# One written-out order of all steps for all engines, and VectorE's dependent waits moved to the next part of the step

**Profiler page.** One profiled execution on the slowest core, in us unless ns is written; L12 is line 12 of the kernel. 1 busy time (PEld: TensorE's weight loads), 2 busy tenths in 40 slices (PEclk: granted clock), 3 DMA queues, 4 the chain that ended last, 5 costly groups with the idle time before them and its releaser, 6 DMA issues.

```text
span 427.8 us, 6593 instructions
## 1 busy us (share of the span) xinstructions
PE 335.1 (78%) x1992; PEld 233.9 (55%) x1992; DVE 274.2 (64%) x1086; ACT 173.3 (41%) x544; POOL 105.6 (25%) x148
## 2 busy tenths in 40 slices
PE   1697798899989789988789977694785725997960
PEld 1354566567756556656556755473563613555850
DVE  2355876775488978798968786855957730435342
ACT  1234476676358544458644456511231100442000
POOL 3122122311020110163210152200053060000772
PEclk9999999999999999999997998689889875998995
DMA  7991390020000000000000004130000005373453
GB/s 270 344 388 50 110 379 29 2 76 2 0 2 0 3 0 2 0 24 19 6 0 2 0 4 138 54 110 0 2 2 20 2 1 128 110 286 99 123 133 89
DMA packets 17670, 32.16 MB, mean 75 GB/s; under 512 B 4313, under 2 KB 11092, under 8 KB 16996
## 3 DMA queue, kind: packets, MB, share of 16 engines
q1 hardware_dynamic: 15140, 28.51, 19.4%
q0 software_dynamic: 2496, 3.25, 3.1%
HBM read 26.62 MB, written 8.84 MB: 83 GB/s over the span
## 4 chain that ended last, share of the span: by engine, by line
PE 30%; DVE 28%; issue 11%; POOL 7%; ACT 6%; DMA 3%; another core or an unknown queue 2%; POOLq 0%; DVEq 0%; ACTq 0%; SPq 0%
PE psum L563 24%; PE psum L572 6%; POOL expert_rows L1587 3%; DVE region_t L1191 2%; DVE bn_stats L1094 2%; DVE region_t L1189 2%; ACT region_t L961 1%; POOL rstd L1549 1%; DVE x_residual L1517 1%; DVE smooth L1252 1%; DVE region_t L1180 1%; ACT region_t L959 1%; DMA expert_out<-region_h 1%; POOL region_b L1601 1%
## 5 line engine op out<-in xcount | busy, mean ns | idle before, releaser
L563 PE MATMUL psum<-region_h,region_b 128*128 128x256 f32 (+1 forms) x352 | 80.4, 364 | 3.0 <-DVE region_b L1501 2.4
L959 ACT ACTIVATE region_t<-region_t,neg_max 128x128 f32<-128x128 f32 x64 | 25.8, 404 | 96.6 <-DVE neg_max L1191 95.7
L563 PEld LDWEIGHTS psum<-region_h,region_b 128*128 128x128 f32 x352 | 55.5, 201 | 11.1 <-issue 4.4
L563 PE MATMUL psum<-region_c,region_h 128*128 128x512 f32 x128 | 60.6, 597 | 1.0 <-DVE w_folded_out L1155 0.9
L1561 POOL TENSOR_TENSOR q_chunk<-q_chunk,q_rope_tmp 128x256 f32<-128x256 f32 x32 | 23.5, 736 | 128.1 <-DVE q_chunk L1170 128.1
L572 PEld LDWEIGHTS psum<-consts,region_t 128*128 128x128 f32 x192 | 24.8, 147 | 38.8 <-issue 29.0
L572 PE MATMUL psum<-consts,region_t 128*128 128x128 f32 x192 | 33.7, 287 | 15.6 <-ACT region_t L907 12.4
L1587 POOL DMA_INDIRECT expert_rows<-h_moe,slot_scatter x32 | 33.0, 1031 | 19.0 <-DVE slot_scatter L1437 11.4
L563 PEld LDWEIGHTS psum<-region_c,region_h 128*128 128x128 f32 x128 | 23.7, 192 | 19.2 <-issue 16.6
L1189 DVE CUSTOM_DVE_ANT_0 region_t<-psum,consts 128x128 f32<-128x128 f32 x64 | 18.3, 285 | 22.4 <-PE psum L563 22.3
L1601 POOL DMA_INDIRECT region_b<-expert_out,slot_gather x20 | 20.6, 1029 | 46.6 <-DMA expert_out<-region_h 40.8
(11 more groups left out here) (190 smaller groups left out, 620.9 us busy)
## 6 DMA issues: line engine op xcount, KB each, us to landing
region_a<-in_experts_dram SPq DMA_DIRECT2D x17, 384.0 KB, 5.8
region_b<-in_experts_dram SPq DMA_DIRECT2D x10, 384.0 KB, 6.7
region_a<-in_fold_dram SPq DMA_DIRECT2D x3, 1152.0 KB, 13.0
expert_out<-region_h SPq DMA_DIRECT2D x8, 256.0 KB, 3.2
region_c<-in_experts_dram SPq DMA_DIRECT2D x5, 384.0 KB, 4.9
expert_rows<-region_g SPq DMA_DIRECT2D x10, 132.5 KB, 10.8
region_h<-expert_rows SPq DMA_DIRECT2D x5, 256.0 KB, 4.6
region_b<-in_fold_dram SPq DMA_DIRECT2D x1, 1152.0 KB, 16.2
```

What stands on the lines that cost most here:

```text
L563: return nc.tensor.matmul(out_, lhsT, rhs, start=first, stop=last)
L959: nc.scalar.activation(pr[:, 0:P], pr[:, 0:P], ACT.Exp, bias=nmax[:, hn, 0:1], scale=-1.0, accum_out=sums[:, hn, 0:1])
```

**Timings so far.**

- time, median of 3 runs: 427.54 us (427.19 to 433.61)
- the profiled execution's own time: 429.67 us
- its span, first to last instruction: 427.8 us
- mean granted TensorE clock: 0.929
- busy: PE, PEld, DVE, ACT, POOL: 335.1, 233.9, 274.2, 173.3, 105.6 us

**Task.**

```python
x = x + attn(layernorm(x))        # 16 heads; q and kv from low-rank latents (192, 64) with rmsnorm and rope,
                                  # causal softmax, heads folded back by w_o
x = x + xattn(layernorm(x), fside, ctx)
        # smooth_quant_linear(x, guw): per-feature scale s = sqrt(amax_x / amax_w), x/s and w*s,
        # per-row int8 rounding, matmul, scale back; silu(gate) * up; the same linear once more with ctx
x = x + ffn(layernorm(x))
        # router: sigmoid(x @ router.T) + bias; 8 groups of 4 experts, the best 3 groups by their top 2,
        # of those the top 4 of 32 experts; weights = scores / (sum + 1e-20) * 2.5
        # each expert takes at most 40 tokens, in order of arrival; silu(G) * U @ W_down, weighted, added back
        # and a shared expert: silu(x @ sg.T) * (x @ su.T) @ sd.T
```

**Patch.** It has three pieces. First, `link` on VectorE no longer waits. It returns the count, and a step's VectorE part (`perform`, now a generator) yields there. The wait is made at the step's next part, which is an item of its own in the list, written `x_back.0+2`, so other steps can stand between the two. Steps with one part wait at once, as before. Second, the rules of `plan()` up to the experts are replaced by a list written out in full, `ORDER`, which all engines walk. It holds the same 630 steps, and 257 further parts (VectorE's alone). The order differs from the one before in many small moves: nearly every step stands within one head of where it stood. Third, three pieces of VectorE arithmetic are shortened: the two `bn_stats` of a layer norm have one wait instead of two, the multiplication by 2.5 in `r_weights` and the comparison in `r_slots` each go into the instruction behind them. `x_back` begins on the first of its two banks without the second.

```diff
-CROSS_AND_ROUTE = (
-    ("x_stats", 0), ("x_norm", 2), ("x_T", 4), ("x_smooth", 2), ("x_scale", 1), ("x_back", 4),
...
+ORDER = """
...
+probsT.17 y_last.0 norm.20 rope.3.2 probsT.18 scores.21 norm.21 y_add.0 y_first.1 y_last.1 scores.22 y_add.1
+x_stats.0 x_stats.0+1 norm.22 norm.20+1 norm.21+1 q.2.3 x_norm.0 probsT.19 qT.3.2 scores.23 rope.2.3 pv.8 x_T.0
...
+PARTS = {"ln1_stats": 2, "x_stats": 2, "r_stats": 2, "latents": 2, "norm": 2, "wx": 3, "x_T": 2, "x_smooth": 3,
+         "x_back": 4, "x_round": 2, "x_gate": 4, "x_smooth2": 3, "x_back2": 3, "x_round2": 2, "x_mm2": 2,
+         "r_groups": 7, "r_best": 7, "r_choose": 5, "r_weights": 6, "r_slots": 5}
...
+def chain_of(step):
+    return ("chain", step[1]) if step[0] == "wx" or step[0][0:2] in ("x_", "r_") else step
...
                 ins.then_inc(sg["dve_chain"], 1)
-                dve.wait_ge(sg["dve_chain"], chain[0])
+                return chain[0]
+
+            def settle(token):
+
+                if token:
+                    dve.wait_ge(sg["dve_chain"], token)
 
             def ln_stats(tag, b):
                 for j in range(NJ):
-                    link(v.bn_stats(stats[:, j, :], xres[:, NJ * b + j, :]))
+                    last = v.bn_stats(stats[:, j, :], xres[:, NJ * b + j, :])
+                yield link(last)
...
                     dve.wait_ge(sg["exp_done"], hn + 1)
-                    link(v.reciprocal(rsum[:, hn, :], sums[:, hn, :]))
+                    yield link(v.reciprocal(rsum[:, hn, :], sums[:, hn, :]))
...
-                    link(v.tensor_scalar(ws_, ws_, 2.5, None, ALU.mult))
-
-                    v.tensor_tensor(h3[:, b % 2, :, W_WT:W_EX], wk,
-                                    ws_.rearrange("p (j o) -> p j o", o=1).broadcast_to([P, NJ, TOPK]), ALU.mult
-                                    ).then_inc(sg["weights_ready"], 1)
+                    v.scalar_tensor_tensor(h3[:, b % 2, :, W_WT:W_EX], wk, 2.5,
+                                           ws_.rearrange("p (j o) -> p j o", o=1).broadcast_to([P, NJ, TOPK]),
+                                           ALU.mult, ALU.mult).then_inc(sg["weights_ready"], 1)
...
+            owed, running = {}, {}
+            for step in steps:
+                if parts_of(step) == 1 and step[0] != "then" and chain_of(step) == step:
+                    for token in perform(step):
+                        settle(token)
+                    continue
+                name = step[1:-1] if step[0] == "then" else step
+                if step[0] != "then":
+                    running[name] = perform(step)
+                settle(owed.pop(chain_of(name), None))
+                owed[chain_of(name)] = next(running[name], None)
```

More of the change, by code:

```diff
@@ L77 @@
 NHOME = SLOTS_A + SLOTS_B + SLOTS_C
-CROSS_AND_ROUTE = (
-    ("x_stats", 0), ("x_norm", 2), ("x_T", 4), ("x_smooth", 2), ("x_scale", 1), ("x_back", 4),
-    ("x_qscale", 1), ("x_round", 2), ("x_qT", 4), ("x_mm", 3), ("x_tanh", 1), ("x_gate", 1), ("x_smooth2", 2),
-    ("x_scale2", 1), ("x_back2", 4), ("x_qscale2", 1), ("x_round2", 2), ("x_qT2", 4), ("x_mm2", 3),
-    ("r_stats", 1), ("r_norm", 2), ("r_T", 4), ("r_logit", 3), ("r_groups", 1), ("r_best", 0),
-    ("r_choose", 1), ("r_weights", 2), ("r_pos", 4), ("r_slots", 1)) + tuple((f"scatter{i}", 4) for i in range(NJ * TOPK))
@@ new lines @@
+norm.27 norm.26+1 pv.11 rope.4.0 norm.27+1 x_qT.0 probsT.24 scores.28 x_mm.0 x_tanh.0 norm.28 q.5.0 probsT.25
+x_gate.0 x_gate.0+1 scores.29 x_gate.0+2 qT.4.0 norm.28+1 probsT.26 x_gate.0+3 rope.5.0 x_smooth2.0
+x_smooth2.0+1 x_smooth2.0+2 wx.1 wx.1+1 wx.1+2 pv.12 x_scale2.0 norm.29 scores.30 probsT.27 norm.29+1 x_back2.0
+x_back2.0+1 x_back2.0+2 q.4.1 x_qscale2.0 qT.5.0 norm.30 norm.30+1 scores.31 pv.13 rope.4.1 x_round2.0
+x_round2.0+1 probsT.28 scores.32 norm.31 norm.31+1 q.5.1 x_qT2.0 norm.32 x_mm2.0 probsT.29 qT.4.1 x_mm2.0+1
@@ new lines @@
+norm.45+1 norm.46 norm.46+1 x_round2.1 x_round2.1+1 probsT.44 scores.47 scores.48 norm.47 norm.47+1 norm.48
+x_qT2.1 q.7.1 qT.6.1 x_mm2.1 x_mm2.1+1 r_stats.1 probsT.45 pv.22 r_stats.1+1 rope.7.1 scores.49 scores.50
+probsT.46 norm.48+1 norm.49 norm.49+1 r_norm.1 norm.50 q.6.2 probsT.47 qT.7.1 scores.51 probsT.48 norm.50+1
+r_T.1 rope.6.2 r_logit.1 r_groups.1 r_groups.1+1 r_groups.1+2 r_groups.1+3 norm.51 r_groups.1+4 r_groups.1+5
+r_groups.1+6 r_best.1 r_best.1+1 r_best.1+2 r_best.1+3 probsT.49 pv.23 r_best.1+4 r_best.1+5 r_best.1+6
@@ new lines @@
+probsT.58 x_back2.2 x_back2.2+1 x_back2.2+2 wx.3+1 x_qscale2.2 scores.62 scores.63 x_round2.2 norm.61 norm.62
+x_round2.2+1 pv.28 scatter.1.7 norm.61+1 norm.62+1 probsT.59 x_qT2.2 probsT.60 pv.29 wx.3+2 probsT.61 x_mm2.2
+x_mm2.2+1 r_stats.2 r_stats.2+1 y_first.6 pv.30 norm.63 norm.63+1 probsT.62 probsT.63 r_norm.2 r_T.2 pv.31
+y_first.7 tail y_last.6 y_last.7 y_add.6 y_add.7 x_stats.3 r_logit.2 x_stats.3+1 r_groups.2 r_groups.2+1
+r_groups.2+2 x_norm.3 r_groups.2+3 r_groups.2+4 r_groups.2+5 r_groups.2+6 r_best.2 r_best.2+1 r_best.2+2
@@ new lines @@
+x_gate.3+2 x_gate.3+3 x_smooth2.3 x_smooth2.3+1 s_add.0 x_smooth2.3+2 s_up.1 x_scale2.3 s_mul.1 s_gate.2
+x_back2.3 x_back2.3+1 scatter.2.4 scatter.2.5 scatter.2.6 scatter.2.7 s_down.1 x_back2.3+2 x_qscale2.3
+x_round2.3 x_round2.3+1 s_add.1 s_silu.2 x_qT2.3 x_mm2.3 x_mm2.3+1 s_up.2 x_mm2.3+2 r_stats.3 r_stats.3+1
+r_norm.3 r_T.3 r_logit.3 s_mul.2 s_down.2 r_groups.3 r_groups.3+1 r_groups.3+2 r_groups.3+3 r_groups.3+4
+s_gate.3 r_groups.3+5 r_groups.3+6 r_best.3 r_best.3+1 r_best.3+2 r_best.3+3 r_best.3+4 r_best.3+5 r_best.3+6
@@ new lines, in parts_of, with step @@
+def parts_of(step):
+    return PARTS.get(step[0], 1) + (step == ("x_mm2", B - 1))
+def chain_of(step):
+    return ("chain", step[1]) if step[0] == "wx" or step[0][0:2] in ("x_", "r_") else step
+def plan():
+    def step(token):
+        name, _, part = token.partition("+")
+        kind, *at = name.split(".")
+        step = (kind,) + tuple(int(i) for i in at)
+        return ("then",) + step + (int(part),) if part else step
+    return [step(token) for token in ORDER.split()] + experts_and_combine()
@@ L200, in plan, with experts_and_combine @@
+def experts_and_combine():
+    steps = []
     turned = 0
@@ L1105, in ln_normalise, with perform @@
                 last.then_inc(sg["h_ready"], 1)
-            for step in steps:
+            def perform(step):
                 kind, a = step[0], step[1:]
@@ L1324, in _ @@
                     b, = a
-                    ln_stats(2, b)
+                    yield from ln_stats(2, b)
                 elif kind == "r_norm":
```

257 lines of the change are left out of this document (113 added, 144 removed).

**Outcome.** Faster: a run takes 3.0% less time than it did.

The changed kernel took 414.69 us (median of 4 runs, 413.83 to 419.04) beside 429.62 us for the kernel before: a ratio of 0.9701, 95% interval 0.9645 to 0.9758. A second series of six runs (e9) gave 0.9743 (0.9707 to 0.9779). Medians are over all runs; ratios and comparisons leave out runs in a slower state, more than 1.5% above the fastest of their kernel. The forecast was 415 us, so the time came out as predicted; its parts did not, as will be seen.

What follows compares the result with a forecast made beforehand. TensorE bounds 47 to 118 us, both TensorE and VectorE 118 to 246, in-order waits the last heads, a chain of small steps the tail. -3.0 - 4.5 - 4.0 - 1.75 + 1.0 = -12.25 us from 427.54: 415 us, range 403 to 428.

Steps and rivals of the forecast that it cites:

- first term: VectorE's separated waits between batch 0's cross part and the heads' end: 50 at 0.11 us, 3.0 us gained.
- All up to 118 us counted as zero: Start to 118 us: no gain counted; from 47 us TensorE is the bound, gain at most 5.7 us.
- The short code: Tail only: fused instructions on the way to the slots save 0.2 us, one layer norm wait less 0.1 us.
- fourth term: Tail up to 358 us: gains of 1.8, 0.75 and 0.3 us less losses of 1.1 us, net 1.75 us gained.
- The covered waits: VectorE waits that another instruction now covers, after batch 0's cross part: 3.0 us gained, bounds 0 and 5.5.
- The chain's close steps: 118 to 246 us: VectorE's waits at x_mm2, h_cross and h_moe shrink, 4.5 us gained, bounds 0 and 7.7.
- rival (a): Attention heads: waits only change places, a third of two gains left, close-place loss 3.5 us; 423.5 us, chance 0.27.
- The new close places: Heads: probsT and norm stand too close in the new list, 1.0 us lost, bounds 0 and 6.
- GpSimd's queue: Attention: some 1.1 us scatters now stand in pairs on POOL, ahead of no root the chain waits for.
- The last heads: 246 to 291 us: PE's waits of 9.2 us shrink, 4.0 us gained, bounds 0 and 9.2.
- The tail: Tail: hole before x_qT filled, y_last freed, fused instructions, less losses at slots and scaled ctx; 1.75 us gained.

Runs made afterwards that it cites:

- e9: The changed kernel unaltered, run again in a second series beside the kernel before: 417.75 us, ratio 0.9743.
- e1: The changed kernel's code with the old order in its list, each step's parts directly together: 424.72 us, 0.992 of the kernel before.
- e2: The changed kernel with the new order only up to batch 0's x_stats, then the old order, parts together: 421.08 us, 0.9831 of the kernel before.
- e11: The changed code in the old order, with layer norm steps of batches 1 and 2 moved earlier: 421.99 us, 0.9858 of the kernel before.
- e12: The kernel before with only one wait for the two bn_stats and the routing's fused instructions: 423.60 us, 0.9878 of the kernel before.
- e5: The changed kernel with every dependent VectorE wait made at once behind its instruction: 422.03 us, 0.9803 of the kernel before.
- e4: The changed kernel with the new order up to the end of attention and the tail in the old order: 417.21 us, 0.9724 of the kernel before.
- e8: The changed kernel with three shared-expert steps in the tail moved out of the way of batch 3's chain: 415.11 us, 0.9679 of the kernel before.
- e6: The changed kernel's order of steps, but each step's parts together at its first part's place: 424.46 us, 0.9872 of the kernel before.

**Why the prediction was right, and where it was not.**

The sum was 12.25 us; the two series show 12.8 and 11.0. The terms did not come out so, they compensated, and that the total was hit is in good part luck. Stage by stage the runs show 3.4 us for the code without the order (e1), 3.8 for the order up to the first cross part, 2.4 for the two periods, 2.2 for the last heads and, for the tail, 1.0 by the first series and a loss of 0.8 by the second, each uncertain by 2 us or more. The prediction had 0.3, nothing, some 5.5, some 5 and some 1.5 (its first term divided by where the waits lie). At equal clock (0.936 and 0.937) the changed kernel took 418.54 to 419.38 us against 428.91 and 429.35, some 10 us; the other 1 to 3 go with its higher clock.

- **All up to 118 us counted as zero: wrong.** e2 is 3.8 us faster than e1, and TensorE's idle time from the first exponential to batch 0's `h_cross` fell from 8.7 to 6.6 us (the stage column shows 4.6 us, but more than half of that is work that stands elsewhere now). The prediction named TensorE's 5.7 us of idle time behind 47 us as the bound of a gain and then dropped it, with the argument that only VectorE's waits were freed. But TensorE waited for steps that the order moves. The largest of these waits, 3.0 us, ends at 37.48 us: it lies ahead of 47 us, where the prediction saw only a few neighbours change places and looked for no wait. Moving one of these neighbours, batch 1's normalisation, cuts it to 0.7 us in e11.
- **The short code, 0.3 us in the fourth term: mis-sized.** It was costed in the tail alone, though it stands in all four batches and in two VectorE-tight periods: e12 measured 5.2 us (3.7 to 6.7), of which the clock has a part that stays open.
- **The covered waits, 3.0 us: right in size**, by e5, though part of it lies where the term had none. The unit price of 0.11 us from the earlier trace rows was 0.12 in the pair above. The Trainium skill ("VectorE: DVE Perf Modes", The DRAIN you can't avoid) has it that a semaphore behind each VectorE instruction costs nothing; these traces disagree for instructions of this size as soon as something independent can stand between. The same section adds that an instruction that is not held starts earlier, and the 0.07 us of the pair are such a case.
- **The chain's close steps, 4.5 us: the named waits fell as forecast, the time did not follow.** `h_moe` went, `x_mm2` halved, but `prob_rsums` (2.1 us) and a wait of TensorE for GpSimd (2.3 us) took their place. The two periods gained 1.2 and 2.9 us in the profile, where some 4 each were forecast; the short code alone has 0.3 and 1.2 of it, the 1.2 with the half-clock stretch gone (0.95 before, 1.00 in e12). In this stage rival (a), waits that change place, describes what happened.
- **The new close places, a loss of 1.0 us: not where it was put.** The waits for ScalarE's copies of `probsT` were to grow; they fell from 8.3 us to the 1.6 of `pv`. What grew was `prob_rsums`, which the prediction expected mostly ahead of 118 us. Rival (a) put the term at 3.5 us, for which neither its value of 1.0 nor its bound of 6 is a reason.
- **GpSimd's queue: wrong in words.** The prediction let scatters in pairs pass, as ahead of nothing that the chain waits for. They were five in a row, and what stood behind was a `rope` that TensorE waits for.
- **The last heads, 4.0 us: right in size, wrong in cause.** The waits were to fall from 9.2 to about 5 us; they are at 8.4. Of the 3.9 us that the stage is shorter, 2.1 are there with the old order too (e1 48.8 us), where the half-clock stretch of 10.24 us is only 3.4 us long; the other 1.7 came where the tail begins (47.0 against e4's 48.7, at a clock of 0.89 in both). `y_last`, no longer behind `r_logit`, ends 0.8 us sooner after the last `pv`; another 0.8 us lie on VectorE, which reaches `h_cross` 2.8 us after it instead of 3.6, since the normalisation now stands ahead of most of `r_groups`. That was 0.75 us in the fourth term.
- **The tail, 1.75 us: the mechanisms right, the value not.** From batch 3's `h_cross` to the slots it took 45.2 us before, 44.5 in the changed kernel and 43.7 in e1, with the old order, all at a clock of 0.89: against the same code the new order loses 0.8 us there. `x_qT` now stands right behind the rounding, which ends at 299.34 + 0.68 = 300.02 us:

```profile
294.11 1.97 PE L549 MATMUL psum<-h_moeT,shared_wT 128*128 128x256 f32 x8
296.84 1.99 PE L549 MATMUL psum<-shared_wT,region_t 128*128 128x256 f32 x8 [0.76 <-DVE region_t L1454]
...
300.08 0.62 PE L558 MATMUL psum<-ident_bf,q_bf 128*128 128x128 bf16 x8 [1.25 <-DVE q_bf L1261]
```

  The hole ahead of `s_down` is 0.76 us, where it was 2.98. But from one rounding to the next the changed kernel takes 11.6 us and e1, with the old order, 11.5; the kernel before took 12.9, because the `s_down` and `s_gate` ahead of its `x_qT` fell into a half-clock stretch (0.51 from 309.1 to 312.5 us) and took 3.03 and 2.58 us, where e1's took 1.99 and 1.89:

```profile
311.19 2.58 PE L563 MATMUL psum<-h_moeT,shared_wT 128*128 128x256 f32 x8
```

  In e1 `x_qT` starts 0.3 us after the rounding ends. So most of the 1.8 us were the clock's. Of the forecast loss at the slots 0.5 us are there (9.6 us from the logits to the slots, 9.2 in e1), and e8 takes them back.

**What to carry to other kernels.**

An edit that saves an instruction or a wait has to be priced at every place where it stands, in the stages where its engine is short, not only on the path one happens to be looking at. Where an engine is called the bound of a stage, its remaining idle time there is the bound of a gain, and a wait in it can have a cause that another order moves. Letting a dependent wait lie behind other work saved 0.12 us of VectorE in the pair shown here, and parts of a step can then stand singly between others: this list's order of whole steps, without that, gave nothing in sum (e6), while three whole steps moved to where TensorE waited took 1.9 us off their stage (e11 against e1).
